# A decoder layer stack on one core: the beginning written out engine by engine, the scatter table's inputs spread out, and two of four chains moved by 6 and 12 slots

## The chip, the cores and the metric

The kernel runs on one core of one Trainium2 chip. The metric is the device time of one execution in microseconds (us). TensorE is PE in the profile (PEld its weight loads), VectorE is DVE, ScalarE is ACT, GpSimd is POOL, SyncE is SP. A "q" behind a name (SPq, POOLq, ACTq) marks the issuing of a DMA from that engine's queue.

## The reference

Three post-norm blocks in float32 on `x` of 4 batches × 256 rows × 256 columns. Cut to what matters:

```
w = codes * repeat(scales, 32, axis=0)                      # for q, k, v, o: 256x2048, 2048x256
q, k, v = x @ wq + bq, x @ wk + bk, x @ wv + bv             # 16 heads of 128
x = layernorm(x + (softmax(q k^T / sqrt(128)) v) @ wo + bo)
x = layernorm(x + down(silu(gate(x)) * up(x)))              # int8 SmoothQuant linears, own weights per batch
vals = top-2 mix over 8 experts of softmax(expert_atom_weights) @ atoms * sigmoid(importance)
x = layernorm(x + x @ W.T + segment_sum((x[:, cols] * vals).T, rows))   # 2048 scattered entries
```

## The kernel before

Each engine has its own instruction list, and the engines meet only at semaphores; every engine executes its list in order. No scheduler is involved: the order is the order in which the Python functions are called for each engine.

**Attention.** Four batches × 8 pairs of heads are 32 units; a unit has two steps, so there are `STEPS` = 64 steps, one head of one batch each. In step `n` PE turns the probabilities of `n` (`turn_probs`), projects q and k of step `n+3` (`project_qk`), half of a v (`project_v`), adds step `n-1` to the output (`project_out`), makes the scores of `n+2` (`scores`) and weighs the values of `n` (`weigh`). Every float32 product is made of three one-pass products (`three`, lines 658 to 660) of a high part and a low part: ACT rounds the high part out of PSUM (`high_*`), DVE subtracts it to get the low part (`low_*`). DVE takes row maxima (`maxima`), ACT exponentials, DVE the inverse sums, and POOL multiplies the probabilities by them (`normalise`).

**Weights.** A group `c` is 128×512 of one matrix (q, k, v, o of a pair in turn). SP loads its codes and its scales (`load_group`, one DMA and four), DVE multiplies them (`make`), ACT rounds (`high`), POOL subtracts (`lower`; group 1 is done by DVE). The codes and scales stand in `STAGES` = 3 buffers, so that the load of `c` waits for `lower(c - 3)`. The first three groups get their scales as 4 rows that PE spreads over the partitions with `blocks` (line 1011).

**The loop and its slots.** All engines run `for n in range(FIRST, STEPS + 1)` with `FIRST` = -3, and guards such as `0 <= n + 1 < STEPS` cut off what does not exist yet. Each step has `PER` = 6 slots, `s = 6 n + i`; `tail(s)` is called at each slot and does all work that is not attention: it stands there by a table of slot numbers. After the last step only `tail` runs, to `END`, slot 528.

**Work in the slots.** From slot 11 to 141 the sparse matrix of the last block is made: a table in HBM is filled with zeros by one DMA (`ZERO_AT`), importance and atoms are multiplied (line 949, 16 float32 products of 8 columns in four bursts from slot `ATOMS_MM`), entries at the same place are added (line 956, 16 float32 products with the 0/1 matrix `same`, in four bursts from slot `SAME_MM`), DVE finds duplicates (`earlier` line 1516, `dup` line 1520), and POOL scatters (`SCATTER_AT`, one per step). The table is then read back (`RAW_AT`) and split into high and low parts (`WALL_AT`).

**Chains.** The second block and the routing of batch `g` are a chain of small dependent steps, slot `CHAIN_AT[g] + t` with `t` from 0 to 103: `X1T` = 0 turns x1 on PE, `ROWS` = 12 turns the scaled rows (it waits for the `h` of the chain before), `ROWS2` = 54 to `DEQ2` = 72 are the second linear, `ADD2` = 74 to `NORM2` = 81 the norm, `X2T` = 84 and `GATE` = 90 and 93 the routing. The wide products of the last block (`FFN_AT`) follow by tables relative to `CHAIN_AT[3]`, and so does the end.

The lines that the text names are those of the profile of the kernel before; in the changed kernel they are higher (658 is 671 there, 503 is 513, 1321 is 1365, 1328 is 1372).

## Time and profile before

| | |
|---|---|
| median of 3 runs | 458.99 us (456.59 to 460.17) |
| the profiled execution | 458.85 us, its span 457.1 us |
| PE busy | 421.5 us, 92% |
| DVE, ACT, POOL busy | 341.2, 293.2, 250.7 us |
| granted TensorE clock, mean | 0.972 |
| step 0 to step 9 | 26.95 to 91.18 us |

The span goes from the first to the last instruction of the core; the time outside it, 1.75 us, is start and end of the execution. "Step n at t" means: PE begins `turn_probs(n)` at t. A row of the timeline has start, duration, engine, line, operation, output<-input, shape, count, and in brackets how long the engine sat idle before it and who released it. The granted clock is a share of 2.4 GHz, so 0.50 is 1.2 GHz.

### The profile page before, as it was taken

The numbers are of one execution on the slowest core, as the hardware profiler recorded it, in microseconds if no ns is written. First come the engines' busy times: TensorE is split into PE (matmuls) and PEld (weight loads), VectorE is DVE, ScalarE is ACT, GpSimd is POOL, SyncE is SP. The second block draws the span as 40 slices with busy tenths as digits, with TensorE's granted clock in tenths as the row PEclk, the third lists the DMA queues.
The fourth block names the chain that finished last, engine by engine and source line by source line (L and its number), as shares of the span: only waits on it lengthen the run. The fifth ranks groups of instructions, "written<-read, shape, count | busy, mean of one in ns | idle before, by whom it ended". The sixth has DMA issues, their size and how long they took to land.

```text
span 457.1 us, 9065 instructions
## 1 busy us (share of the span) xinstructions
PE 421.5 (92%) x3127; PEld 394.9 (86%) x3127; DVE 341.2 (75%) x792; ACT 293.2 (64%) x760; POOL 250.7 (55%) x326
## 2 busy tenths in 40 slices
PE   5779999899999999999999999999999987999684
PEld 2768999799999999999989999989899986787473
DVE  1376946988887876778879878799889875675766
ACT  2275534577777679987778778778769764453421
POOL 5184423499988776877445463055575432724333
PEclk9998979999999999999999999999999998999869
DMA  4517899345565666001333341026423000000011
GB/s 137 138 52 230 190 132 239 94 87 111 115 108 118 139 176 210 2 1 47 94 95 114 113 106 27 1 70 102 122 66 93 2 1 0 1 1 0 2 47 46
DMA packets 41171, 39.21 MB, mean 86 GB/s; under 512 B 7165, under 2 KB 39645, under 8 KB 40669
## 3 DMA queue, kind: packets, MB, share of 16 engines
q1 hardware_dynamic: 38120, 36.62, 33.2%
q0 software_dynamic: 2624, 1.72, 2.3%
q8 instruction: 25, 0.41, 0.4%
q10 hardware_dynamic: 380, 0.30, 0.2%
q14 instruction: 22, 0.17, 0.1%
HBM read 35.39 MB, written 3.22 MB: 84 GB/s over the span
## 4 chain that ended last, share of the span: by engine, by line
PE 59%; DVE 15%; ACT 9%; POOL 8%; issue 7%; DMA 1%; ACTq 0%; POOLq 0%; DVEq 0%
PE qk_ps L658 5%; PE qk_ps L660 4%; PE qk_ps L659 4%; PE ptp L717 4%; PE out_ps L658 3%; PE score L658 3%; PE score L659 3%; PE score L660 3%; PE o_ps L658 3%; PE o_ps L660 3%; PE o_ps L659 3%; PE out_ps L660 3%; PE out_ps L659 3%; PE v_ps L658 2%; PE v_ps L659 2%
## 5 line engine op out<-in xcount | busy, mean ns | idle before, releaser
L516 POOL TENSOR_SCALAR prob<-prob,rinv 128x256 f32<-128x256 f32 x128 | 82.2, 678 | 114.5 <-DVE rinv L1315 114.4
L503 POOL TENSOR_TENSOR w_lo<-code,w_hi 128x512 fp32r<-128x512 f32 x55 | 79.8, 1453 | 29.8 <-ACT w_hi L1060 29.5
L658 PE MATMUL qk_ps<-xt_hi,w_hi 128*128 128x256 f32 x256 | 79.4, 310 | 6.7 <-DVE qk_lo L1321 3.0
L1321 DVE SCALAR_TENSOR_TENSOR qk_lo<-qk_ps,bias,qk_hi 128x256 fp32r<-128x256 f32 x128 | 55.8, 477 | 24.7 <-ACT qk_hi L1091 24.2
L660 PE MATMUL qk_ps<-xt_hi,w_lo 128*128 128x256 f32 x256 | 73.5, 287 | 0.0
L659 PE MATMUL qk_ps<-xt_lo,w_hi 128*128 128x256 f32 x256 | 73.4, 287 | 0.0
L1099 ACT ACTIVATE o_hi<-o_ps,bias 128x256 fp32r<-128x256 f32 x64 | 30.5, 477 | 58.2 <-PE o_ps L660 58.0
L1081 ACT ACTIVATE prob<-score,negmax 128x256 f32<-128x256 f32 x128 | 59.9, 478 | 7.6 <-DVE negmax L1333 7.4
L1091 ACT ACTIVATE qk_hi<-qk_ps,bias 128x256 fp32r<-128x256 f32 x128 | 54.0, 477 | 14.9 <-PE qk_ps L660 14.7
L658 PEld LDWEIGHTS qk_ps<-xt_hi,w_hi 128*128 128x128 f32 x256 | 49.8, 194 | 8.3 <-DVE qk_lo L1321 4.0
L1333 DVE TENSOR_REDUCE negmax<-score 128x2 f32<-128x512 f32 x64 | 43.6, 682 | 10.6 <-PE score L660 10.0
L659 PEld LDWEIGHTS qk_ps<-xt_lo,w_hi 128*128 128x128 f32 x256 | 50.1, 196 | 0.0
L660 PEld LDWEIGHTS qk_ps<-xt_hi,w_lo 128*128 128x128 f32 x256 | 49.9, 195 | 0.0
L1311 DVE TENSOR_TENSOR pt_lo<-ptp,pt_hi 128x512 fp32r<-128x512 f32 x64 | 44.0, 687 | 3.0 <-ACT pt_hi L1074 1.0
L1060 ACT CAST w_hi<-code 128x512 fp32r<-128x512 f32 x56 | 35.0, 629 | 15.9 <-DVE code L1296 11.5
L658 PE MATMUL out_ps<-w_hi,o_hi 128*128 128x256 f32 x128 | 39.9, 312 | 3.9 <-DVE o_lo L1328 3.9
L1328 DVE SCALAR_TENSOR_TENSOR o_lo<-o_ps,bias,o_hi 128x256 fp32r<-128x256 f32 x64 | 30.7, 479 | 15.3 <-ACT o_hi L1099 15.0
L717 PE MATMUL ptp<-ident,prob 128*128 128x128 f32 x256 | 39.0, 275 | 2.4 <-POOL prob L516 2.3
L1074 ACT CAST pt_hi<-ptp 128x512 fp32r<-128x512 f32 x64 | 37.7, 588 | 2.6 <-PE ptp L717 2.5
L658 PE MATMUL score<-qk_hi 128*128 128x256 f32 x128 | 37.8, 295 | 0.0
L658 PE MATMUL v_ps<-w_hi,xt_hi 128*128 128x256 f32 x128 | 37.6, 294 | 0.0
L1296 DVE TENSOR_TENSOR code<-code,scal 128x512 f32<-128x512 f32 x40 | 33.2, 831 | 4.8 <-DMA scal<-in_L_attn_wo_scales 3.8
(302 smaller groups left out, 1288.2 us busy)
## 6 DMA issues: line engine op xcount, KB each, us to landing
code<-in_L_attn_wq_codes SPq DMA_DIRECT2D x14, 256.0 KB, 2.6
code<-in_L_attn_wv_codes SPq DMA_DIRECT2D x14, 256.0 KB, 2.6
code<-in_L_attn_wo_codes SPq DMA_DIRECT2D x14, 256.0 KB, 2.8
scal<-in_L_attn_wo_scales SPq DMA_DIRECT2D x56, 64.0 KB, 2.5
scal<-in_L_attn_wq_scales SPq DMA_DIRECT2D x52, 64.0 KB, 3.6
code<-in_L_attn_wk_codes SPq DMA_DIRECT2D x13, 256.0 KB, 2.7
scal<-in_L_attn_wk_scales SPq DMA_DIRECT2D x52, 64.0 KB, 3.7
scal<-in_L_attn_wv_scales SPq DMA_DIRECT2D x52, 64.0 KB, 3.4
```

Source lines behind the costliest of these rows:

```text
L503: pool.tensor_tensor(weights(c, w_lo_sb), code[c % STAGES][:, :], weights(c, w_hi_sb).bitcast(F32), ALU.subtract).then_inc(w_lo["pool"], 1)
L516: pool.tensor_scalar(prob[n % 2][:, q, :], prob[n % 2][:, q, :], rinv[n % 2][:, q:q + 1], 1.0, ALU.mult, ALU.mult).then_inc(prob_made, 1)
L658: pe.matmul(dst, lh, rh, start=start, stop=False)
L659: pe.matmul(dst, lh, rl, start=False, stop=False)
L660: return pe.matmul(dst, ll, rh, start=False, stop=stop)
L717: last = pe.transpose(ptp[:, k, q * P:(q + 1) * P], prob[n % 2][:, q, k * P:(k + 1) * P], ident[:, :])
L1074: act.copy(flat(pt_hi), flat(ptp)).then_inc(pt_high, 1)
L1081: last = act.activation(prob[n % 2][:, q, :], score[:, q, :], ACT.Exp, bias=negmax[n % 2][:, q:q + 1], accum_out=rowsum[n % 2][:, q:q + 1])
L1091: act.activation(qk_hi[n % 2][:, m, :], qk_ps[:, m, :], ACT.Identity, bias=bias[:, at:at + 1]).then_inc(qk_high, 1)
L1311: dve.tensor_tensor(flat(pt_lo), flat(ptp), flat(pt_hi).bitcast(F32), ALU.subtract).then_inc(pt_low, 1)
L1321: dve.scalar_tensor_tensor(qk_lo[n % 2][:, m, :], qk_ps[:, m, :], bias[:, at:at + 1], qk_hi[n % 2][:, m, :].bitcast(F32), ALU.add, ALU.sub ...
L1333: dve.tensor_reduce(negmax[n % 2][:, :], score[:, :, :], AX.X, ALU.max, negate=True).then_inc(max_made, 1)
```

## The change

1. **The beginning.** The steps -3 to -1 of the loop are gone. Each engine has their calls written out ahead of the loop in an order of its own; v of unit 0 is made whole there, and the first half of v of unit 1 stands at step 0 (before: at step 0 as well). q and k of step 1 go to the PSUM bank `ptp` instead of `qk_ps` (`qk_bank`), so that they need not wait for the reading of step 0. Batch 1's x is turned into `link_ps` instead of `ptp`.
2. **Filler.** Eleven transposes of the identity (`keep_busy`) stand on PE around `turn_x(0)`.
3. **Stages.** `STAGES` = 5; the three groups with spread scales are still three (`BLOCKED`). SP issues groups 3 to 7 at once ahead of its loop, and later groups one step earlier. Group 5 is lowered by DVE, groups 3 and 4 by POOL ahead of the loop, and `add_bias` stands behind the weights.
4. **Loads spread.** The zeros of the table go in eight DMAs, one every 5 slots from slot 8, instead of one at slot 12; the loads for the last blocks go from slot 24 to 60, x of batches 2 and 3 from 18 and 30 to 54 and 66; the index row is loaded a step sooner.
5. **Sums in one pass.** `same` is written in the one-pass format and multiplies `halves`, the high and low part of `scaled` side by side (16 columns); three small DVE operations more make and add them. Both sets of products go in eight bursts of two tiles instead of four of four; `SAME_MM` 34 → 36.
6. **Tables.** `CHAIN_AT` [190, 258, 326, 393] → [190, 252, 314, 393], `SCATTER_AT` 51 → 57, `RAW_AT` 144 → 150, `WALL_AT` 157 → 161. `tanh_t` shares the memory of `row`.

```diff
-STAGES = 3
+STAGES = 5
+BLOCKED = 3
-FIRST = -3
-    return FIRST - 1 if c < 3 else max(c - 5, -1) if c < 8 else c - 6 if c < 32 else c if c < 44 else c + 4
+    return -1 if c < 6 else c - 5 if c < 8 else c - 6 if c < 32 else c if c < 44 else c + 4
-    return "dve" if c == 1 else "pool"
+    return "dve" if c in (1, 5) else "pool"
-CHAIN_AT = [190, 258, 326, 393]
+CHAIN_AT = [190, 252, 314, 393]
-IDX_TURN, MIX_TURN, ATOMS_MM, SAME_MM = 15, 20, 24, 34
-ZERO_AT, FFN_IN = 12, 24
+IDX_TURN, MIX_TURN, ATOMS_MM, SAME_MM = 15, 20, 24, 36
+ZERO_AT, ZERO_BY, FFN_IN = 8, 5, 60
+X_IN = {2: 54, 3: 66}
-SCATTER_AT = 51
-RAW_AT = 144
-WALL_AT = 157
+SCATTER_AT = 57
+RAW_AT = 150
+WALL_AT = 161
+        halves = tenant(1, "halves", [P, NS_TILES, 2 * EXPERTS], F32R)
+        def qk_bank(n):
+            return ptp if n == 1 else qk_ps
...
+            for c in range(BLOCKED, 8):
+                load_group(sp, c)
-            for s in range(PER * FIRST, END):
+            for s in range(END):
-                    for c in range(STAGES, NG):
-                        if max(prep_step(c) - 2, FIRST) == n:
+                    for c in range(8, NG):
+                        if max(prep_step(c) - 3, 0) == n:
                             load_group(sp, c)
...
             lower(0)
             lower(2)
-            for n in range(FIRST, STEPS + 1):
+            lower(3)
+            normalise(0)
+            lower(4)
+            normalise(1)
+            for n in range(STEPS + 1):
...
                         if part8 == 0:
                             pe.wait_ge(scaled_made, 1)
-                        for t in range(4 * quarter, 4 * quarter + 4):
-                            last = pe.matmul(link_ps[:, t * EXPERTS:(t + 1) * EXPERTS], same[:, t, :],
-                                             scaled[:, t * EXPERTS:(t + 1) * EXPERTS], start=True, stop=True)
+                        for t in range(2 * part8, 2 * part8 + 2):
+                            last = pe.matmul(link_ps[:, 2 * t * EXPERTS:2 * (t + 1) * EXPERTS], same[:, t, :],
+                                             halves[:, t, :], start=True, stop=True)
...
+            def keep_busy(times):
+                for _ in range(times):
+                    pe.transpose(flat(v_ps)[:, 0:P], ident[:, :], ident[:, :])
             pe.wait_ge(consts, 2)
+            keep_busy(6)
             turn_x(0, flat(score))
+            keep_busy(5)
...
+            for n in range(2):
+                for m in range(2):
+                    project_qk(n, m)
+            scores(0)
+            turn_x(1, link_ps)
+            project_v(0, 0)
+            project_v(0, 1)
+            scores(1)
+            for m in range(2):
+                project_qk(2, m)
+            for n in range(STEPS + 1):
...
             dve.wait_ge(bias_ready, 1)
-            for n in range(FIRST, STEPS + 1):
-                if n == -1:
-                    low_x(1, flat(ptp))
+            low_qk(0)
+            make(3)
+            maxima(0)
+            low_qk(1)
+            inverse_sums(0)
+            make(4)
+            low_x(1, link_ps[:, :])
+            maxima(1)
+            low_v(0)
+            inverse_sums(1)
+            make(5)
+            low_qk(2)
+            lower(5)
+            for n in range(STEPS + 1):
```

The first place is POOL's beginning, behind its constants. `prob0<-prob0` is `normalise` of an even step, `xb<-xb,bo_row` is `add_bias`, `w_lo` is `lower`. Before:

```order
L503 TENSOR_TENSOR w_lo0<-code0,w_hi0 128x512 [waits w_hi,consts]
L503 TENSOR_TENSOR w_lo0<-code2,w_hi0 128x512 [waits w_hi]
L516 TENSOR_SCALAR prob0<-prob0,rinv0 128x256 [waits rinv_made]
L516 TENSOR_SCALAR prob0<-prob0,rinv0 128x256
L510 TENSOR_TENSOR xb0<-xb0,bo_row 128x512 [waits xt_turned,bo_in]
L503 TENSOR_TENSOR w_lo0<-code0,w_hi0 128x512 [waits w_hi]
L503 TENSOR_TENSOR w_lo1<-code1,w_hi1 128x512 [waits w_hi]
L516 TENSOR_SCALAR prob1<-prob1,rinv1 128x256 [waits rinv_made]
L516 TENSOR_SCALAR prob1<-prob1,rinv1 128x256
L510 TENSOR_TENSOR xb1<-xb1,bo_row 128x512 [waits xt_turned]
L503 TENSOR_TENSOR w_lo1<-code2,w_hi1 128x512 [waits w_hi]
```

The same stretch of POOL now:

```order
L513 TENSOR_TENSOR w_lo0<-code0,w_hi0 128x512 [waits w_hi,consts]
L513 TENSOR_TENSOR w_lo0<-code2,w_hi0 128x512 [waits w_hi]
L513 TENSOR_TENSOR w_lo0<-code3,w_hi0 128x512 [waits w_hi]
L526 TENSOR_SCALAR prob0<-prob0,rinv0 128x256 [waits rinv_made]
L526 TENSOR_SCALAR prob0<-prob0,rinv0 128x256
L513 TENSOR_TENSOR w_lo1<-code4,w_hi1 128x512 [waits w_hi]
L526 TENSOR_SCALAR prob1<-prob1,rinv1 128x256 [waits rinv_made]
L526 TENSOR_SCALAR prob1<-prob1,rinv1 128x256
L520 TENSOR_TENSOR xb0<-xb0,bo_row 128x512 [waits xt_turned,bo_in]
```

Group 3 and group 4 stand ahead of the probabilities of steps 0 and 1 respectively, group 5 has left POOL, and both `add_bias` stand behind `normalise(1)`.

The second place is DVE in the last steps of attention. `amax_w` and `inv_amax_w` are the weights' maxima for chain 3, `q_scale`, `q_inv` and `diag` the row scales of chain 2's second linear, `o_lo` the low part that PE's `project_out` waits for. Before, from the `o_lo` of the last step but one to that of the last:

```order
L1328 SCALAR_TENSOR_TENSOR o_lo<-o_ps,bias,o_hi 128x256 [waits o_high]
L1311 TENSOR_TENSOR pt_lo<-ptp,pt_hi 128x512 [waits pt_high]
L1364 TENSOR_REDUCE amax_w<-gu_t 128x2 [waits base_made,dw_t_made]
L1364 TENSOR_REDUCE amax_w<-dw_t 128x1
L1374 TENSOR_SCALAR amax_w<-amax_w 128x3 [waits dve_step]
L1375 RECIPROCAL inv_amax_w<-amax_w 128x3 [waits dve_step]
L1364 TENSOR_REDUCE q_scale<-out_ps1 128x4 [waits rows_turned]
L1398 TENSOR_SCALAR q_scale<-q_scale 128x4 [waits dve_step]
L1399 RECIPROCAL q_inv<-q_scale 128x4 [waits dve_step]
L1404 TENSOR_TENSOR diag<-ident,q_scale 128x256 [waits inv_made]
L1328 SCALAR_TENSOR_TENSOR o_lo<-o_ps,bias,o_hi 128x256 [waits o_high]
```

The same stretch now, and the two rows behind it:

```order
L1372 SCALAR_TENSOR_TENSOR o_lo<-o_ps,bias,o_hi 128x256 [waits o_high]
L1355 TENSOR_TENSOR pt_lo<-ptp,pt_hi 128x512 [waits pt_high]
L1372 SCALAR_TENSOR_TENSOR o_lo<-o_ps,bias,o_hi 128x256 [waits o_high]
L1462 SCALAR_TENSOR_TENSOR h_79<-out_ps1,q_scale,row 128x256 [waits row_made,product_made]
L1462 SCALAR_TENSOR_TENSOR h_79<-out_ps1,q_scale,row 128x256
```

The eight rows of chains 2 and 3 between the two `o_lo` have moved two steps up, and the `h` of chain 2 (`DEQ2`) stands right behind the last `o_lo`.

## Rows read from the trace of the kernel before

**Rows 1.** Windows: length, busy us (count) by engine, granted clock, DMA share, GB/s.

```profile
36.00:38.00 2.00, 2.00 (x9) 1.48 (x8) 0.88 (x3) 1.47 (x4) 0.00 (x0) 0.50 0.62 200
59.00:66.00 7.00, 7.00 (x34) 6.75 (x34) 3.09 (x3) 0.36 (x1) 1.27 (x1) 0.51 1.09 128
383.50:386.50 3.00, 3.00 (x13) 2.81 (x13) 1.44 (x5) 0.99 (x2) 0.58 (x2) 0.50 0.00 0
```

**Rows 2.** Timeline of PE: starts of steps 0, 1, 2, 9 and 10.

```profile
26.95 0.60 PE L717 MATMUL ptp<-ident,prob 128*128 128x128 f32 x4
31.58 0.66 PE L717 MATMUL ptp<-ident,prob 128*128 128x128 f32 x4
40.90 0.60 PE L717 MATMUL ptp<-ident,prob 128*128 128x128 f32 x4
...
91.18 0.66 PE L717 MATMUL ptp<-ident,prob 128*128 128x128 f32 x4 [0.36 <-POOL prob L516]
95.98 0.60 PE L717 MATMUL ptp<-ident,prob 128*128 128x128 f32 x4
```

**Rows 3.** Timeline of PE in the beginning.

```profile
16.98 0.58 PE L658 MATMUL qk_ps<-xt_hi,w_hi 128*128 128x256 f32 x1 [1.92 <-DVE qk_lo L1321]
17.36 0.42 PE L659 MATMUL qk_ps<-xt_lo,w_hi 128*128 128x256 f32 x1
17.58 0.42 PE L660 MATMUL qk_ps<-xt_hi,w_lo 128*128 128x256 f32 x1
...
34.08 0.36 PE L658 MATMUL qk_ps<-xt_hi,w_hi 128*128 128x256 f32 x1 [1.85 <-POOL w_lo L503]
...
37.14 1.77 PE L742 MATMUL out_ps<-xb,ident 128*128 128x512 f32 x2
```

**Rows 4.** Timeline of POOL, 27.5 to 34 us.

```profile
27.62 2.55 POOL L503 TENSOR_TENSOR w_lo<-code,w_hi 128x512 fp32r<-128x512 f32 x2
30.15 1.38 POOL L516 TENSOR_SCALAR prob<-prob,rinv 128x256 f32<-128x256 f32 x2
31.49 1.27 POOL L510 TENSOR_TENSOR xb<-xb,bo_row 128x512 f32<-128x512 f32 x1
32.72 1.27 POOL L503 TENSOR_TENSOR w_lo<-code,w_hi 128x512 fp32r<-128x512 f32 x1
```

**Rows 5.** A row of the page's costliest groups: busy us, mean ns, idle before.

```profile
L1321 DVE SCALAR_TENSOR_TENSOR qk_lo<-qk_ps,bias,qk_hi 128x256 fp32r<-128x256 f32 x128 | 55.8, 477 | 24.7 <-ACT qk_hi L1091 24.2
```

**Rows 6.** The tile `link`: durations in ns, min/median/max; two records per product.

```profile
L949 PE MATMUL link<-mix_t,atoms_imp x32: 252/253/380, 53.7 to 61.1; 64*128 64x8 f32 x32
L956 PE MATMUL link<-scaled,same x32: 171/256/256, 69.0 to 74.9; 128*128 128x8 f32 x32
```

**Rows 7.** Timelines of PE and DVE around the products of lines 949 and 956.

```profile
53.72 1.06 PE L949 MATMUL link<-mix_t,atoms_imp 64*128 64x8 f32 x8
59.59 1.87 PE L949 MATMUL link<-mix_t,atoms_imp 64*128 64x8 f32 x8
77.90 1.94 DVE L1516 TENSOR_TENSOR earlier<-same,before 128x1024 f32<-128x1024 f32 x1
85.37 0.66 PE L717 MATMUL ptp<-ident,prob 128*128 128x128 f32 x4 [1.74 <-POOL prob L516]
```

**Rows 8.** Waits of PE, 360 to 400 us: in total, times, longest; then DVE's timeline.

```profile
PE out_ps L658 <- DVE o_lo L1328: 3.7, 3, 2.2
PE out_ps L884 <- ACT x L1153: 0.8, 1, 0.8
...
381.18 0.66 DVE L1364 TENSOR_REDUCE q_scale<-out_ps 128x4 f32<-128x512 f32 x1
382.64 0.48 DVE L1328 SCALAR_TENSOR_TENSOR o_lo<-o_ps,bias,o_hi 128x256 fp32r<-128x256 f32 x1
```

**Rows 9.** Timelines of PE and DVE at the end of chain 0's second linear.

```profile
268.15 0.39 PE L872 MATMUL out_ps<-q_t 128*128 128x256 bf16 x2
270.57 0.86 DVE L1418 SCALAR_TENSOR_TENSOR h<-out_ps,q_scale,row 128x256 f32<-128x256 f32 x2
```

More of the change, by code:

```diff
@@ L73, in groups_at @@
 def groups_at(n):
-    return [c for c in range(3, NG) if prep_step(c) == n]
+    return [c for c in range(6, NG) if prep_step(c) == n]
 def lowered_by(c):
-    return "dve" if c == 1 else "pool"
+    return "dve" if c in (1, 5) else "pool"
 def count_by(who, c):
@@ L379, in load_group @@
                 rows = scales[g].rearrange("(k b) f -> b k f", k=KT)[:, :, pair * 256:(pair + 1) * 256]
-            if c < STAGES:
+            if c < BLOCKED:
                 eng.dma_start(block_rows[:, k, :].rearrange("b (k f) -> b k f", k=2), rows).then_inc(blocks_in, 16)
             eng.dma_start(code[k][:, :].rearrange("p (k f) -> p k f", k=2), src).then_inc(w_in[k], 16)
-            for b in range(4) if c >= STAGES else []:
+            for b in range(4) if c >= BLOCKED else []:
                 eng.dma_start(scal[k][b * BLK:(b + 1) * BLK, :].rearrange("p (k f) -> p k f", k=2),
@@ L682, in project_qk @@
                 for k in range(KT):
-                    last = three(qk_ps[:, m, :], hi[:, m, k, par * P:(par + 1) * P], lo[:, m, k, par * P:(par + 1) * P],
+                    last = three(qk_bank(n)[:, m, :], hi[:, m, k, par * P:(par + 1) * P], lo[:, m, k, par * P:(par + 1) * P],
                                  xt_hi[b % 2][:, k, :], xt_lo[b % 2][:, k, :], k == 0, k == KT - 1)
@@ L1090, in high_qk @@
                     at = m * HEADS + head_of(n)
-                    act.activation(qk_hi[n % 2][:, m, :], qk_ps[:, m, :], ACT.Identity,
+                    act.activation(qk_hi[n % 2][:, m, :], qk_bank(n)[:, m, :], ACT.Identity,
                                    bias=bias[:, at:at + 1]).then_inc(qk_high, 1)
@@ L1251, in _ @@
             high(2)
-            for n in range(FIRST, STEPS + 1):
-                if n == -1:
-                    high_x(1, flat(ptp))
-                if 0 <= n < STEPS:
+            high_qk(0)
+            high_qk(1)
+            high(3)
+            exponentials(0)
+            high_x(1, link_ps[:, :])
+            high(4)
+            high_v(0)
+            exponentials(1)
+            high_qk(2)
+            high(5)
+            for n in range(STEPS + 1):
+                if n < STEPS:
                     high_probs(n)
                 tail(PER * n)
-                if 0 <= n + 1 < STEPS:
+                if 2 <= n + 1 < STEPS:
                     exponentials(n + 1)
@@ L1515, in tail @@
                         dve.wait_ge(masks, 3)
-                        then(dve.tensor_tensor(earlier[:, tiles, :], same[:, tiles, :],
+                        then(dve.tensor_tensor(earlier[:, tiles, :], same[:, tiles, :].bitcast(F32),
                                                before[:, :].unsqueeze(1).broadcast_to([P, 8, P]), ALU.mult))
```

122 lines of the change are left out of this document (67 added, 55 removed).

## The prediction

> **What bounds the kernel now.** I read the windows first, then PE's timeline from step to step, then what ended PE's waits. PE is busy for 92% of the span, and between steps 9 and 10 nothing is missing: 4.80 us for 36 products and four transposes [rows 2]. So a saving has to come from places where PE waits or runs slowly. There are two. The beginning: steps 0 to 9 last 64.2 us where nine steps of 4.80 would be 43.2 [rows 2]; the rest is extra products (lines 742, 930 to 956), waits, and a granted clock of 0.50 at 36 to 38 us and 0.51 at 59 to 66 us [rows 1]. The end: between 360 and 400 us PE waits 3.7 us for `o_lo` and 0.8 us for chain 2's x2 [rows 8], and the clock is at 0.50 again at 383.5 to 386.5 [rows 1].
>
> **The written-out beginning.** Up to 16.98 us PE makes q and k of step 0 and then idles 1.92 us, since step 1 must write the bank that ACT and DVE are still reading [rows 3]. With `ptp` for step 1 its twelve products follow at once, from about 15.1 (16.98 - 1.92, the end of step 0's) at 0.21 apart, which is 1.2 GHz (17.36 and 17.58 [rows 3]): done at 17.7. Scores of step 0 follow, to 18.8. Then DVE's own list is the longest: two `negmax`, three `make`, `qk_lo` twice two, `xt_lo`, `v_lo`. These eight of 512 or 2×256 columns cost 0.6 to 0.9 us each (a `qk_lo` is 0.477, two to a step [rows 5]), 6.2 together, and 0.7 us are lost once to ACT's exponentials: 25.7. Step 3's q and k wait for that (they overwrite `qk_ps`), while step 0's probabilities and half of v are done before it, in PE's idle time. From 25.7: q and k 1.44 (12 at 0.12), scores 0.72, weighing 0.72, so step 1 begins at 28.6 instead of 31.58 [rows 2].
>
> Step 1 to 2 took 9.32 us [rows 2]. The reason stands in POOL's rows: `lower` twice from 27.62, probabilities, `add_bias` from 31.49, and only then `lower(5)`, 32.72 to 34.0, for which PE idles 1.85 us and after which the clock falls [rows 3, 4, 1]. In the new order group 5 is lowered by DVE right behind `qk_lo` of step 2, at about 26.3, groups 3 and 4 come to POOL while it had been idle, and nothing stands between `lower` and its use. Codes and scales for them are issued at 4 to 18 us, ahead of need. So step 1 takes 4.80 plus the residual product: 1.77 us at half clock [rows 3], 0.8 at full. Step 2 begins at 34.3 instead of 40.90: **6.6 us**. Bounds: 4 if ACT and DVE meet worse than I laid them out, 8 if better.
>
> `keep_busy`: the first six transposes run while x is on its way, cost nothing. The five behind may push the first spread product back by up to 0.4 us, but step 0's first product waits for `w_lo` of DVE; I take 0. What they give is a rival, below; the sum has nothing for them.
>
> **Products of the sparse matrix.** Line 949 runs 16 products in four bursts, 1.06 us each, and in the fourth the clock is down: 1.87 us [rows 7]; the granted clock is 0.51 for the 7 us around it [rows 1]. PE had no idle time before, only bursts of 8-column products that took about as long as the attention work between them. In eight bursts of half the length the same work is spread over eight slots and each burst is half as long as the work beside it. I expect the clock to stay: 7 us × 0.49 = **3.4 us**; bounds 0 and 3.4. Line 956: 32 records become 16; a record is 0.13 us (1.06/8 for the like product [rows 7], medians of 253 and 256 ns [rows 6]); up to 2.1, I take **1.8 us**, lower bound 0 if one record of 16 columns is as slow as two of 8. Against it: eight more changes between attention and burst at 0.1 each (0.36 after a break against 0.28, the difference [rows 3] shows in part): **+0.8**. Three more small DVE operations between `scaled` and the sums, and two at their end, hidden in PE's work by slots of distance; but `earlier` and `dup` then meet in steps 7 and 8, and DVE is what stalled step 8: an `earlier` takes 1.94 us, and PE waits 1.74 us for the probabilities behind it [rows 7]. That stall I keep, and add **0.6** for the operations. Steps 2 to 9: 50.3 - 3.4 - 1.8 + 0.8 + 0.6 = 46.5, so step 9 begins at 80.8 instead of 91.18: **10.4 us** in all.
>
> **Loads.** The DMA share is 1.09 at 59 to 66 us [rows 1], with the zeros, weights, x and the last block's inputs at once, but PE was full at that time, so taking the zeros apart gains nothing by itself. It is what lets the earlier steps be denser: after it, the same weights and zeros must come in 80 us and not in 91. Five stages give each group one more step of lead. Cost nothing, with a rival.
>
> **Chains.** Chain 1 moves exactly one step, chain 2 exactly two, so each of their instructions keeps its place within a step. Work on PE is the same; only idle time can be saved. In the last steps PE has no projections, so its own chain (turn, `pt_lo`, weigh, `o_lo`) sets the pace, and DVE has chain 2's `q_scale` to `diag` (381.18 to 382.64) in front of the last `o_lo` [rows 8]. These move two steps up, under the cover of projections, and the list shows nothing between the last two `o_lo` but `pt_lo`. Of 3.7 + 0.8 us of waits I take 3.6 as gone, the rest being the latency of steps without projections; what is late next is POOL, which adds x to chain 2's `h` shortly before chain 3's norm. The clock fell behind the longest of these waits: 3 us at half [rows 1], of 1.5 us I take 0.8. Together **4.4 us**; bounds 0 and 7. Chain 3's own latency at the end stays.
>
> Chains 0 and 1, and 1 and 2, now overlap longer. `ROWS` of a chain came 8 slots behind the `DEQ2` whose `h` it waits for, now 2. The second product begins at 268.15 and `h` is done by 271.4 [rows 9], 3.3 us later; PE reaches `ROWS` 4 slots behind that product, 24 products and four transposes, also 3.3 us. So a wait of 0 to 1 us at two places: **+0.6**, with the thicker DVE lists; bounds -1 and 3. `WALL_AT` comes two slots nearer to the last scatter, on engines with slack: 0.
>
> **Sum**, against the profiled execution's own 458.85 us (the median is 458.99): 458.85 - 10.4 - 4.4 + 0.6 = **444.6 us**, 3.1% faster.
>
> **Rivals.**
> (a) *The clock rises early.* If the eleven transposes and the spread products let the clock be at 2.4 GHz when step 0's projections start, 24 products at 0.12 instead of 0.21 save 2.2 us, all on the path to `qk_lo`: 442.4. For it: PE would be busy nearly all the time from 1.6 us. Against: before, it was nearly all busy from 3.9 to 15 us as well, and the products at 17.4 are still 0.21 apart [rows 3]. In the Trainium skill, page "TensorE: Matmul & The Clock Gate", "Part 4: PE-mode transpose" says that transpose mode doesn't count as PE-busy in the same way; by that rule the filler gains nothing, and the time is 444.6 or up to 0.4 above it. No row of before holds transposes alone.
> (b) *Given back.* The bursts still pull the clock down once (+3.4), DVE stalls steps 7 and 8 once more as it did step 8 (+1.74 [rows 7]), since it holds nearly as much work as before in 10 us less, and half of the end's gain is lost to POOL (+2.2): 452.0.
> (c) *DMA sets the pace.* With shares of 1.09 [rows 1] already, weights come late in steps 3 to 8 and `make` waits; step 9 stays near 91 us: 455.0, the early gain gone.
> (d) *Slower: the bursts keep the clock down.* They now reach over slots 24 to 43, some 23 us of PE's time, instead of 24 to 37. If the clock, once fallen, stays at 1.2 GHz until the last of them, all of this doubles nearly as the fourth burst did (1.87 against 1.06 [rows 7]): +23 us, 467. It decides for slower once the low stretch costs more than 14.2 us, that is over 28 us on the clock at half rate. Against it: bursts of 956, no shorter, at 69 to 75 us ran at full clock (171 to 256 ns [rows 6]).
>
> **How the numbers follow.** 444.6 as laid out 0.52; (a) 0.15; (b) 0.22; (c) 0.07; (d) 0.04. About 1% (4.6 us) is what a measurement of this kernel can tell. (a), the forecast and (b) are faster by more: 0.88 with the worst of (b) taken off; within 1%: (c) and that rest, 0.08; slower 0.04. The range runs from 438, where the best bounds of beginning and end come together (8 + 3.4 + 2.1 and 7, with nothing lost), to 453, just over (b): it leaves out (c), (d) and the edges, some 0.2.
>
> **What would show it.** Step 1 near 28.6, step 2 near 34.3, step 9 near 80.8 us. The first projections 0.21 apart (0.12: rival a). Granted clock 1.00 through the bursts of eight (else b or d). `make` with no wait on `scal` (else c). No wait of PE on `o_lo` above 1 us after step 61, and PE's waits on `ROWS` under 1 us. Wrong would be the forecast above all if PE idles somewhere in steps 2 to 9 behind DVE, or if chain 3, unmoved, has a later start than the shorter steps allow.

## The result, and the profile after

The changed kernel takes **453.61 us** (median of 11 executions, 452.38 to 455.72) against 459.76 (456.59 to 460.81) for the kernel before on the same chip: a ratio of 0.9887, 95% interval 0.9861 to 0.9912. That is faster by 1.1%, not by 3.1%, and 0.6 us outside the forecast's range. The profiled execution took 452.78 us with a span of 451.0 (before: 458.85 and 457.1), so the spans differ by as much as the times, 6.1 us.

PE's timeline first: the starts of steps 0, 1, 2, 9, 10 and 11, then of 50, 61, 62 and 63, and the turn of chain 3's x. The line 717 of before is 735 now.

```profile
20.75 0.49 PE L735 MATMUL ptp<-ident,prob 128*128 128x128 f32 x3
25.73 0.49 PE L735 MATMUL ptp<-ident,prob 128*128 128x128 f32 x3
31.63 0.60 PE L735 MATMUL ptp<-ident,prob 128*128 128x128 f32 x4
78.57 0.66 PE L735 MATMUL ptp<-ident,prob 128*128 128x128 f32 x4 [0.90 <-POOL prob L526]
86.40 0.49 PE L735 MATMUL ptp<-ident,prob 128*128 128x128 f32 x3
91.14 0.60 PE L735 MATMUL ptp<-ident,prob 128*128 128x128 f32 x4
...
300.00 0.49 PE L735 MATMUL ptp<-ident,prob 128*128 128x128 f32 x3
363.30 0.49 PE L735 MATMUL ptp<-ident,prob 128*128 128x128 f32 x3
367.72 0.49 PE L735 MATMUL ptp<-ident,prob 128*128 128x128 f32 x3
374.17 0.60 PE L735 MATMUL ptp<-ident,prob 128*128 128x128 f32 x4
384.25 0.44 PE L815 MATMUL v_ps<-ident,x 128*128 128x128 f32 x2 [1.15 <-ACT x L1189]
```

Against [rows 2] step 2 is 9.3 us sooner and step 9 12.6. Then 3 us are lost at once: step 9 itself lasts 7.83 us where [rows 2] has 4.80 between steps 9 and 10. At step 11 (before: 100.74) 9.6 us are left. The same reading of the kernel before gives 306.48 for step 50, 376.82 for step 63, 389.23 for the turn of chain 3's x: the lead is 6.5 us at step 50, only 2.65 at step 63, then 5.0, and 6.1 at the end. So the beginning gave about what was forecast, and the rest of the lead was lost where the moved chains were to add to it.

The windows of the new kernel (columns as in [rows 1]):

```profile
50.00:60.00 10.00, 9.85 (x75) 8.96 (x73) 6.34 (x11) 4.33 (x12) 2.74 (x4) 1.00 0.92 160
70.00:80.00 10.00, 7.46 (x55) 6.38 (x54) 9.76 (x18) 4.81 (x12) 4.38 (x6) 1.00 0.38 88
80.50:83.50 3.00, 2.78 (x13) 2.81 (x14) 2.41 (x6) 1.02 (x4) 0.97 (x2) 0.50 0.66 190
370.50:373.50 3.00, 2.62 (x12) 2.62 (x13) 1.41 (x4) 0.99 (x4) 1.03 (x2) 0.50 0.00 0
```

The granted clock is full through the products of line 967 (949 before), which lie at 44.4 to 55.4 us. At 70 to 80 us PE is busy for 7.46 us of 10 and DVE for 9.76: DVE sets the pace there, and the clock is at 0.50 behind it. That fall isn't part of every profile: of the nine with this stall of DVE six have it and three keep 1.00 there (after_again, c2_late and no_fill, below). Step 9 then lasts 6.53 us instead of 7.83, so the fall costs 1.3 us. DVE's timeline from 75.7 us:

```profile
75.72 1.21 DVE L1572 TENSOR_REDUCE dup<-earlier 128x8 f32<-128x1024 f32 x1
...
77.64 0.17 DVE L1574 CAST idx_f<-spare_i 128x16 f32<-128x16 int32 x1
77.84 0.25 DVE L1575 TENSOR_TENSOR idx_f<-idx_f,place_f 128x16 f32<-128x16 f32 x1
78.12 0.42 DVE L1576 TENSOR_TENSOR idx_f<-idx_f,dup 128x16 f32<-128x16 f32 x1
78.58 1.21 DVE L1577 TENSOR_TENSOR place<-place_f,idx_f 128x16 uint32<-128x16 f32 x1
79.71 0.86 DVE L1365 SCALAR_TENSOR_TENSOR qk_lo<-qk_ps,bias,qk_hi 128x256 fp32r<-128x256 f32 x2
```

and POOL's beside it:

```profile
77.23 1.29 POOL L526 TENSOR_SCALAR prob<-prob,rinv 128x256 f32<-128x256 f32 x2 [5.38 <-DVE rinv L1359]
78.49 1.27 POOL L513 TENSOR_TENSOR w_lo<-code,w_hi 128x512 fp32r<-128x512 f32 x1
```

`place` has 16 columns, as the two rows ahead of it, and takes 1.21 us: it ends at 79.79, just behind POOL's `w_lo` (79.76). `qk_lo` stands behind it, and PE waits for `qk_lo`. PE's waits between 20 and 110 us, and between 360 and 400 (those answer to [rows 8]):

```profile
PE qk_ps L671 <- DVE qk_lo L1365: 2.4, 3, 1.5
PE ptp L735 <- POOL prob L526: 0.9, 1, 0.9
...
PE out_ps L671 <- DVE o_lo L1372: 3.9, 3, 2.6
PE out_ps L855 <- ACT q_t L1176: 1.4, 1, 1.4
PE v_ps L815 <- ACT x L1189: 1.1, 1, 1.1
```

The wait for `o_lo` was to go; it is 3.9 us instead of 3.7, the longest 2.6 instead of 2.2. DVE's list in front of that `o_lo`:

```profile
366.36 0.69 DVE L1408 TENSOR_REDUCE amax_w<-gu_t 128x2 f32<-128x512 f32 x1
...
367.70 0.66 DVE L1408 TENSOR_REDUCE q_scale<-out_ps 128x4 f32<-128x512 f32 x1
...
370.35 0.48 DVE L1372 SCALAR_TENSOR_TENSOR o_lo<-o_ps,bias,o_hi 128x256 fp32r<-128x256 f32 x1
```

The eight rows left the last step and stand in DVE's list of step 61, at 366.36 to 369.23; then come `v_lo` and `negmax`, and only then the `o_lo` of step 61, for which PE waits in step 62 (367.72 to 374.17). PE's last projection of q and k is issued in step 60 and its last half of a v in step 61, so step 62 has no more cover than step 63, the last one.

The tile `link` (to compare with [rows 6]):

```profile
L967 PE MATMUL link<-mix_t,atoms_imp x32: 252/253/273, 44.4 to 55.4; 64*128 64x8 f32 x32
L974 PE MATMUL link<-halves,same x16: 172/256/277, 60.2 to 67.3; 128*128 128x16 f32 x16
```

A record of 16 columns takes what one of 8 did (median 256 ns), and there are half as many.

### The profile page after: what moved, and what is told of

It reads as the page before. It is cut to its first block, busy times and chain, and to the rows that moved or that the text cites. A ratio compares the mean times of both kernels' runs of the same rounds, so it can differ in the third digit from the quotient of the medians.

```text
span 451.0 us, 9063 instructions
## 1 busy us (share of the span) xinstructions
PE 416.9 (92%) x3122; PEld 391.1 (87%) x3122; DVE 344.5 (76%) x796; ACT 293.2 (65%) x760; POOL 247.5 (55%) x325
## 4 chain that ended last, share of the span: by engine, by line
PE 60%; DVE 21%; ACT 9%; issue 5%; POOL 3%; DMA 1%; POOLq 0%; ACTq 0%; DVEq 0%
PE qk_ps L671 5%; PE qk_ps L673 4%; PE qk_ps L672 4%; PE ptp L735 4%; PE out_ps L671 3%; DVE qk_lo L1365 3%; PE o_ps L671 3%; PE score L671 3%; PE o_ps L673 3%; PE o_ps L672 3%; PE score L672 3%; PE score L673 3%; ACT prob L1117 3%; PE out_ps L673 3%; PE out_ps L672 3%
## 5 line engine op out<-in xcount | busy, mean ns | idle before, releaser
L526 POOL TENSOR_SCALAR prob<-prob,rinv 128x256 f32<-128x256 f32 x128 | 79.7, 645 | 112.9 <-DVE rinv L1359 112.8
L513 POOL TENSOR_TENSOR w_lo<-code,w_hi 128x512 fp32r<-128x512 f32 x54 | 77.8, 1442 | 26.7 <-ACT w_hi L1096 26.5
L671 PE MATMUL qk_ps<-xt_hi,w_hi 128*128 128x256 f32 x252 | 78.3, 311 | 4.5 <-DVE qk_lo L1365 3.2
L673 PE MATMUL qk_ps<-xt_hi,w_lo 128*128 128x256 f32 x252 | 72.3, 287 | 0.0
L672 PE MATMUL qk_ps<-xt_lo,w_hi 128*128 128x256 f32 x252 | 72.2, 286 | 0.0
L1135 ACT ACTIVATE o_hi<-o_ps,bias 128x256 fp32r<-128x256 f32 x64 | 30.5, 477 | 59.1 <-PE o_ps L673 58.9
L1377 DVE TENSOR_REDUCE negmax<-score 128x2 f32<-128x512 f32 x64 | 43.6, 681 | 10.5 <-PE score L673 10.4
L671 PE MATMUL o_ps<-pt_hi,v_hi 128*128 128x256 f32 x128 | 36.9, 288 | 0.0
```

Of the source, the lines that this page charges most:

```text
L513: pool.tensor_tensor(weights(c, w_lo_sb), code[c % STAGES][:, :], weights(c, w_hi_sb).bitcast(F32), ALU.subtract).then_inc(w_lo["pool"], 1)
L526: pool.tensor_scalar(prob[n % 2][:, q, :], prob[n % 2][:, q, :], rinv[n % 2][:, q:q + 1], 1.0, ALU.mult, ALU.mult).then_inc(prob_made, 1)
L671: pe.matmul(dst, lh, rh, start=start, stop=False)
L672: pe.matmul(dst, lh, rl, start=False, stop=False)
L673: return pe.matmul(dst, ll, rh, start=False, stop=stop)
L1377: dve.tensor_reduce(negmax[n % 2][:, :], score[:, :, :], AX.X, ALU.max, negate=True).then_inc(max_made, 1)
```

## The experiments

Two theories stood for the shortfall: that the moved chains cost instead of giving (with what the beginning gave as forecast), or that the beginning's lead is lost by itself later, wherever the chains stand. Steps are named by PE's turn of the probabilities; "from 33 to 63" is the time between the starts of these steps.

### Chains put back, and moved alone

```diff
 c_back        (on the changed kernel)   CHAIN_AT = [190, 258, 326, 393]
 c1_only       (on the changed kernel)   CHAIN_AT = [190, 252, 326, 393]
 c2_six        (on the changed kernel)   CHAIN_AT = [190, 258, 320, 393]
 before_moved  (on the kernel before)    CHAIN_AT = [190, 252, 314, 393]
```

> The changed kernel with the chains where they were (CHAIN_AT 190, 258, 326, 393), all else as changed. Theory M (the moved chains cost): the lead over the kernel before was 9.6 us at step 11 and 2.7 at step 63, so without the move more of it should reach the end: about 450 to 451 us, ratio 0.980 to 0.983, and step 63 at least 6 us ahead of before. Theory F (the forecast's: the moves gain, and the lead was lost in steps 33 to 63 for other reasons, such as the later reading of the table): 454 to 458 us, ratio 0.990 to 0.998.

> Only chain 1 is moved (252), chain 2 stands at 326. Theory M: between the changed kernel and the one with both back, 451 to 453; if the cost sits in the two-slot distance at the join of chains 0 and 1 (a wait of 0.9 us) this one carries about 1 us of it. Theory F: 454 to 456.

> Chain 1 back at 258, chain 2 moved by 6 slots only (320), so that the eight DVE rows of its row scales stand one step before the last instead of two. Theory M with the cost in the last steps: if their place among steps 60 to 63 decides, this differs from both back by 1 us or more, 449 to 453. Theory F: half the gain of moving chain 2 remains, so faster than both back by 1 to 2 us.

> The kernel before with only the chains moved (190, 252, 314, 393). Theory M: slower than before by 2 to 4 us, ratio 1.004 to 1.009. Theory F: faster by 3 to 4.5 us, ratio 0.990 to 0.993, with no wait on o_lo above 1 us after step 61.

All on one chip, kernel before 457.61 us. c_back: 450.99 us, ratio 0.9864 (0.9821 to 0.9906). c1_only: 452.4, 0.9893 (0.9846 to 0.9939). c2_six: 451.6, 0.9876 (0.9833 to 0.9919). before_moved: 461.44, 1.0107 (1.0062 to 1.0152).

The moves by themselves, on a kernel without any of the rest, make it slower by 1.07%, with an interval that excludes no change. On the changed kernel putting them back gives 2.6 us by the medians, but these intervals overlap. The profiles agree better with each other: from 33 to 63 the kernel before takes 168.23 us and before_moved 174.15; c_back 168.61 and the changed kernel 174.54. So 5.9 us are lost there in both pairs. Part of it is work that came in from behind: 2.9 us are regained after step 63 in the one pair and 2.7 in the other, which leaves a cost of 3.0 and 3.2 us. The spans are only 2.4 us apart (459.5 and 457.1) in the one pair and 1.2 in the other (451.0 and 449.8), because the kernels with moved chains happened to be ahead at step 33 already, by 0.5 and 2.0 us. c1_only and c2_six lie between and can't be told apart. The second theory falls: with the chains back, the lead over the kernel before is 6.9 us at step 33 and still 6.6 at step 63. The places: steps 61 and 62 take 4.42 and 6.45 us instead of c_back's 3.84 and 3.62, and step 49 takes 8.20 instead of 6.85. That is 3.4 and 1.35 us more; a difference of single steps also holds the work that moved into or out of them. PE's timeline in step 49, of the changed kernel and then of c_back:

```profile
296.92 1.10 PE L760 MATMUL out_ps<-xb,ident 128*128 128x512 f32 x2 [1.93 <-ACT x L1189]
```

```profile
296.87 1.10 PE L760 MATMUL out_ps<-xb,ident 128*128 128x512 f32 x2 [0.57 <-ACT x L1189]
```

The wait is the difference (1.93 us and 0.57), and ACT's timeline in the changed kernel shows what stands ahead of that `x`:

```profile
292.83 0.42 ACT L1237 ACTIVATE row<-h 128x256 f32<-128x256 f32 x1 [2.05 <-DVE h L1462]
...
295.27 0.58 ACT L1242 COPY gu_t<-link 128x512 f32<-128x512 f32 x1
295.73 1.04 ACT L1189 ACTIVATE x<-out_ps,shift,rstd 128x256 f32<-128x256 f32 x2
```

PE comes to step 49 1.3 us sooner than in c_back (291.80 and 293.10), but ACT has idled 2.05 us for chain 1's `h`, which now stands in this step, and has `gu_t` ahead of `x` as well. It begins `x` at 295.73, in c_back at 295.70: the lead is gone.

### Chain 2 later

This edit and those of the next four sections are made on c_back.

```diff
-CHAIN_AT = [190, 258, 326, 393]
+CHAIN_AT = [190, 258, 332, 393]
```

> Chain 1 stands where before had it and chain 2 six slots later (332 in place of 326), so that its eight DVE rows of q_scale to diag fall into the step behind attention's last but one. The opposite direction to the change. Theory A (these rows cost where they stand in front of an o_lo, and cost least behind the last): steps 61 to 63 without a wait on o_lo over 1 us, 448 to 450. Theory B (chain 2's own length then holds back chain 3 and the end): x of chain 3 is turned later, 452 to 455.

454.9 us (452.6 to 457.88), ratio 0.992 (0.9891 to 0.995). PE's waits for `o_lo` did fall, from 3.7 to 1.6 us, the longest to 0.8, but other waits came: 2.8 us for `x` of ACT ahead of chain 3's turn, 1.2 for `row`, 0.8 for `v_lo`. So `o_lo` alone is not the price of the end. For chain 2, 332 is worse than 326 (c_back: 450.39 to 451.59 us); 320 (c2_six) can't be told from 326, and 314 was run only with chain 1 moved as well.

### DVE's rows in steps 7 and 8

```diff
-                for half, at in ((0, SAME_MM + 6), (1, SAME_MM + 10)):
+                for half, at, dup_at in ((0, 30, 33), (1, 37, 40)):
...
-                    if s == at + 2:
+                    if s == dup_at:
...
-                if s == SAME_MM + 14:
+                if s == SAME_MM + 12:
```

> The chains stand where c_back has them. DVE's two halves of earlier and dup move from slots 42 to 48 to slots 30 to 40, and place from slot 50 to 48; no operation is left out. Theory A (DVE's load in steps 7 and 8 is what stretches steps 8 and 9 to 7.4 and 7.8 us and lets the clock fall at 82 us): steps 8 and 9 take 5 to 5.5 us each, the clock stays at 1.00 from 20 to 300 us, step 11 begins 4 to 6 us sooner than c_back's 93.3, total 445 to 448. Theory B (DVE is full from step 2 to step 9, so that the work only stalls PE earlier): step 11 within 1 us of 93.3, total 450 to 452.

447.5 us (446.5 to 447.86), ratio 0.9757 (0.9716 to 0.9798). Starts of steps 8 to 10, and the windows:

```profile
73.35 0.60 PE L735 MATMUL ptp<-ident,prob 128*128 128x128 f32 x4
78.11 0.60 PE L735 MATMUL ptp<-ident,prob 128*128 128x128 f32 x4
82.86 0.60 PE L735 MATMUL ptp<-ident,prob 128*128 128x128 f32 x4
```

```profile
70.00:80.00 10.00, 10.00 (x87) 10.00 (x86) 8.77 (x22) 7.42 (x22) 5.12 (x6) 1.00 0.66 108
80.00:90.00 10.00, 10.00 (x87) 10.00 (x86) 7.76 (x18) 7.54 (x22) 8.59 (x8) 1.00 0.76 196
```

Steps 8 and 9 take 4.76 and 4.75 us instead of c_back's 7.44 and 7.84, and PE is never idle. Step 11 begins at 87.61 instead of 93.28: 5.7 us, of which the total keeps 3.5. At step 63 there are still 5.3; 1.5 are lost before chain 3's x is turned (377.65 and 381.50), where the granted clock of dups_early is 0.50 at 372.3 to 375.7 us and c_back's profile has no fall. The DVE rows had room in steps 5 and 6: step 6 takes 6.87 us instead of 6.72.

### The four small rows only

```diff
-                if s == SAME_MM + 14:
+                if s == SAME_MM + 17:
```

> As c_back, but DVE's four small rows that make place stand behind qk_lo and negmax of step 8 instead of ahead of them; earlier and dup stay where the change has them. In c_back the last three take 0.25, 0.42 and 1.21 us and end together with POOL's prob and w_lo, where the same rows took 0.17 to 0.18 us with POOL idle (best). Theory A (a DVE row of two SBUF inputs waits for POOL's running one, and qk_lo waits behind it): place takes about 0.2 us, PE's wait of 1.5 us for qk_lo falls below 0.7, step 9 takes 6.0 to 6.5 us instead of 7.83, total 1 to 2 us below c_back, 449 to 450. Theory B (place's own conversion is slow, or DVE is late in any case from the dups): place takes 1.2 us at its new place, or steps 8 and 9 keep 7.4 and 7.8 us, 450.5 to 451.5.

449.34 us (448.92 to 450.13), ratio 0.9821 (0.9784 to 0.9858). DVE's timeline, then POOL's:

```profile
79.27 0.87 DVE L1365 SCALAR_TENSOR_TENSOR qk_lo<-qk_ps,bias,qk_hi 128x256 fp32r<-128x256 f32 x2
80.06 0.68 DVE L1377 TENSOR_REDUCE negmax<-score 128x2 f32<-128x512 f32 x1
80.66 0.78 DVE L1574 CAST idx_f<-spare_i 128x16 f32<-128x16 int32 x1
...
81.89 0.17 DVE L1577 TENSOR_TENSOR place<-place_f,idx_f 128x16 uint32<-128x16 f32 x1
```

```profile
80.12 1.28 POOL L513 TENSOR_TENSOR w_lo<-code,w_hi 128x512 fp32r<-128x512 f32 x1
```

`place` takes 0.17 us. Now it is the cast that runs long, 0.78 us, and again it ends (81.44) just behind POOL's `w_lo` (81.40), while `qk_lo` and `negmax`, which read PSUM, ran beside POOL undisturbed. So it is not the operation but what POOL does beside it. Step 9 takes 4.80 us instead of 7.84, step 8 stays at 7.45: the dups' share. Of the 3.0 us in step 9 1.7 are the four rows (6.53 in the three profiles with the stall at full clock), and 1.3 the fall of the clock that c_back's profile has at 82.4 to 85.8 us and this one has not. The first theory is shown in the rows; for the total the two intervals overlap.

### Four bursts

```diff
-                    if s == ATOMS_MM + part8:
+                    if s == ATOMS_MM + part8 and part8 < 4:
...
-                        for t in range(2 * part8, 2 * part8 + 2):
+                        for t in range(4 * part8, 4 * part8 + 4):
...
-                    dve.wait_ge(deltas_made, 8)
+                    dve.wait_ge(deltas_made, 4)
```

> The chains stand where c_back has them; the sixteen products with atoms are issued in four bursts of four tiles in slots 24 to 27, as before the change, and the one-pass sums keep their eight bursts. Theory A (the length of a burst decides over the clock, as predicted: 3.4 us): the granted clock falls to 0.50 around 45 to 55 us, 3 us slower at step 9, then up to 2 us of it absorbed since DVE, not PE, sets steps 8 and 9: 452.5 to 454. Theory B (the clock fell before for another reason, the wait ahead of the fourth burst or the stretch before it): clock 1.00 there, 450.5 to 451.5.

454.57 us (448.71 to 455.51), ratio 0.9852 (0.9763 to 0.9942). Window, and PE's third and fourth burst:

```profile
52.00:58.00 6.00, 6.00 (x28) 5.75 (x28) 2.68 (x3) 0.00 (x0) 1.15 (x1) 0.50 1.08 174
```

```profile
50.34 1.06 PE L967 MATMUL link<-mix_t,atoms_imp 64*128 64x8 f32 x8
52.71 1.87 PE L967 MATMUL link<-mix_t,atoms_imp 64*128 64x8 f32 x8
```

The clock fell at 51.6 us, behind the third burst as in the kernel before, with no wait of PE ahead of it. Step 4 takes 12.45 us instead of 9.1, but step 5 takes 4.75 instead of 6.21, since four of the eight short bursts stand there: steps 4 and 5 together take 17.20 us and 15.32, so the eight bursts gain 1.9 us. The clock itself is worth more: 6.8 us at half are 3.4 at most. The four additional breaks take about 1.2 of it back. By c_back's timeline a burst of four records takes 0.54 us to the next product and one of eight, at full clock, 0.98, and the products on either side of a burst take 0.22 and 0.21 us instead of 0.12: about 0.3 us for a break. The spans are 3.0 us apart (452.8 and 449.8), but 1.1 of it comes behind step 63, where the clock falls once more in four_bursts (379.3 to 382.7 us) and not in c_back. So short bursts keep the clock, and are worth 1.9 us. One of the executions took 448.71 us at a mean granted clock of 0.986 where the others have 0.968 to 0.972, so the fall seems not to come every time.

### Without the filler

```diff
-            keep_busy(6)
...
-            keep_busy(5)
```

> The chains stand where c_back has them, and the eleven filler transposes of keep_busy are left out; nothing else differs. It prices the filler. Theory A (the filler is worth nothing, since in the profile of c_back the clock rose only at 17.6 us, as before): within 0.5 us of c_back's 451.0, that is 450.5 to 451.5, first projection at or before c_back's, clock rising at 14 to 22 us. Theory B (the filler lifts the clock in most executions, as in the profile of the changed kernel, where it was full from 5.2 to 8.6 us and again from 15.4): 1 to 2.6 us slower, 452 to 453.6, clock rising after 20 us.

449.78 us (448.98 to 452.74), ratio 0.9824 (0.9768 to 0.988): not slower than c_back, and by the profile PE's first projection comes at 11.38 us instead of 11.69, step 0 0.7 us sooner. (Its profile has no fall of the clock in step 9 where c_back's has one, which is 1.3 us of the difference between the profiles.) The changed kernel again, for a second profile:

> The changed kernel itself once more, with the same filler, for a second profile and beside the others on one chip. Theory A (what the filler does to the clock differs from execution to execution): in this profile the clock rises once at 14 to 18 us and step 0 begins at 22.3 to 23.0, not at 20.75 as in the first; 452 to 454.5. Theory B (the filler lifts the clock in this kernel each time, and c_back's chains took that away by chance): full from about 5 us again, step 0 at 20.8.

454.17 us (453.43 to 455.26), ratio 0.9907 (0.9883 to 0.9931). PE in its beginning, and the same two rows of the first profile of the changed kernel:

```profile
4.58 1.27 PE L1027 MATMUL v_ps<-ident 128*128 128x128 f32 x5
5.96 2.04 PE L1036 MATMUL link<-block_rows,blocks 4*128 4x512 f32 x2
```

```profile
4.62 0.98 PE L1027 MATMUL v_ps<-ident 128*128 128x128 f32 x5
5.53 1.12 PE L1036 MATMUL link<-block_rows,blocks 4*128 4x512 f32 x2
```

In the first profile the clock rose at 5.2 us, behind transposes only, and the spread products ran at full rate; it fell back at 8.6. In the second it rose at 16.4, and step 0 began at 22.50 instead of 20.75. Of ten profiles of kernels with the filler two had the early rise (the first, and after_maxima_late), the others rose at 14.6 to 17.6 us, those without filler at 15.5 to 17.1. The second profile's step 9 begins at 80.34 and its step 11 at 91.62: of the first one's lead of 1.75 us 0.5 is left there, as its clock fell in step 9 and the second's did not, and at step 33 both are at 199.6 to 199.7.

### All together, and the price of one pass

best is c_back with dups_early's slots and no filler. best_two_pass has in it the edit below; DVE's four small rows that split `scaled` and add the two sums become one copy, and `same` is float32 again:

```diff
-                            last = pe.matmul(link_ps[:, 2 * t * EXPERTS:2 * (t + 1) * EXPERTS], same[:, t, :],
-                                             halves[:, t, :], start=True, stop=True)
+                            last = pe.matmul(link_ps[:, t * EXPERTS:(t + 1) * EXPERTS], same[:, t, :],
+                                             scaled[:, t * EXPERTS:(t + 1) * EXPERTS], start=True, stop=True)
```

> The chains as in c_back, earlier, dup and place in the slots of dups_early, and no filler transposes, all together. If the three gains add (c_back 2.6 us against the changed kernel, dups_early 3.5 us and no_fill 1.2 us against c_back): 446 to 447. If the filler costs nothing and its 1.2 us was scatter between executions: 447.5 as dups_early.

> As best, but the sums over equal indices are float32 products of scaled again, 32 records of 8 columns in two passes, still in eight bursts, and DVE's operations that split scaled and add the two sums are gone (four small ones). It prices the one-pass sums where nothing of DVE covers them. Theory A (predicted): 1.8 us slower than best between steps 6 and 9, or up to 2.1. Theory B (a record of 16 columns costs the same as two of 8, or the time lies beside other waits): within 0.5 us of best.

best: 446.46 us (445.86 to 446.77), ratio 0.9737 (0.969 to 0.9784). best_two_pass: 446.87 (445.95 to 447.74), 0.9744 (0.9694 to 0.9794). In the profiles steps 6 and 7 take 7.64 and 5.64 us with two passes against 6.89 and 5.19: 1.2 us for 16 records less, net of those rows, and the spans differ by 0.9. By the times the two can't be told apart.

### DVE's rows in the last steps

```diff
 best_dw:
-GU_NEXT, DW_NEXT = 42, 52
+GU_NEXT, DW_NEXT = 42, 50
 best_maxima_late (12) and after_maxima_late (24, on the changed kernel):
-                    if t == DW_NEXT + 2 and g + 1 < B:
+                    if t == DW_NEXT + (12 if g == B - 2 else 2) and g + 1 < B:
```

> As best, but the weights of the second linear of the next chain are turned two slots sooner (50 in place of 52), and with them DVE's four rows of amax_w: of the eight rows that stand in front of the last o_lo, four leave. Theory A (the pile-up in front of the last o_lo costs its length): PE's wait of 2.2 us for o_lo falls to 1 us or less, 1 to 1.4 us faster than best. Theory B (in the steps without projections PE waits in any case for the chain turn, pt_lo, weigh, o_hi, o_lo): the wait falls but the end moves by less than 0.5 us.

> As best, but DVE's four rows of amax_w and inv_amax_w for chain 3 (2.1 us from the first's start to the next row's) move from in front of q_scale and the last o_lo to behind the statistics of the last x1, where DVE has been idle for 3.5 us; PE's, ACT's and POOL's orders stay. best_dw had moved them by two slots over no other DVE row, so it changed nothing in front of the last o_lo. Theory A (what stands in DVE's list in front of an o_lo in the last steps costs its own length up to the wait): PE's wait of 2.2 us for the last o_lo falls to 0.8 to 1.2 us, total 1 to 1.5 us below best, 445.0 to 445.5. Theory B (the last o_lo is held by ACT or by the transposes ahead): wait over 1.8 us, total as best.

> The changed kernel with the same four rows moved from step 61 to behind the statistics of the last x1. In it all eight rows of chains 2 and 3 stand in front of v_lo, negmax and o_lo of step 61, behind which PE waits 2.57 us and the clock falls. Theory A (the moved rows cost their length there too): that wait falls to 1.2 us or less, steps 61 and 62 take 1.2 us less together, and without the fall of the clock 1.5 us more come back: 451 to 452.5. Theory B (the moved chains cost elsewhere, in PE's order): within 0.5 us of after_again, 453.7 to 454.7.

best_dw: 446.37 us, ratio 0.9737 (0.9688 to 0.9787), longest wait for `o_lo` still 2.2 us. It settles nothing, as the slots it moved the rows over hold no other DVE row. best_maxima_late: **443.89 us** (443.5 to 444.22), 0.9706 (0.9665 to 0.9746). after_maxima_late: 453.3 (450.7 to 454.9), 0.991 (0.9875 to 0.9945). PE's waits between 360 and 400 us in best, then in best_maxima_late:

```profile
PE out_ps L671 <- DVE o_lo L1370: 3.7, 3, 2.2
```

```profile
PE out_ps L671 <- DVE o_lo L1370: 2.6, 3, 1.3
```

In the changed kernel it falls from 2.6 to 1.3 as well. The turn of chain 3's x comes at 374.54 us instead of 377.02, 2.5 us sooner, more than the 1 to 1.5 expected. The granted clock stayed full there, while in best it is 0.50 from 371.3 to 374.7 us. That the shorter wait is what kept it is not shown: best_dw, with the wait of 2.2 us, kept it as well and has the turn at 376.18, 0.8 us before best, and so did c_back and c1_only; the other seven profiles with that wait have the fall, and neither of the two with a wait of 1.3 has it. In after_maxima_late that turn is 1.5 us sooner than in after_again (383.06 and 384.59) and the total 0.9 by the medians; its executions scatter by 4 us, so this pair shows the wait and the turn, not the total.

best_maxima_late is the fastest: 2.9% faster than the kernel before, where the change brought 1.1%. Its interval overlaps that of best, and the spans are 2.5 us apart (442.5 and 445.0).

## Why the prediction was wrong

The sign was right, and the sum (444.6 us) missed by 9.0 us, or by 8.2 against the profiled execution. By the timelines of the first profile: 0.8 us at step 11, 0.6 between steps 11 and 33, and 6.7 behind step 33, where 2.9 were lost and 3.8 were to be gained (the last 0.1 is rounding).

**The step that failed: "These move two steps up, under the cover of projections".** The eight rows came to step 61, and PE waits for that step's `o_lo` in step 62, which has no projection. It waits longer than it had for the last `o_lo` (2.6 against 2.2 us), the sum of these waits went from 3.7 to 3.9 us where 3.6 were to go, and the clock falls there as it did before (0.50 at 370.5 to 373.5 us). The order showed the rows out of the way of the last `o_lo`; which step they had gone to had to be laid beside the last `project_qk`. after_maxima_late shows half of them to cost 1.3 us of PE's wait. Moving chain 1 and 2 was to save 4.4 us and cost 0.6; before_moved shows it to cost: 3.0 us behind step 33 by the profiles, 4.9 by the ratio (0.0107 times 458), 2.4 by the spans. The waits at the joins, 0 to 1 us each, were as said: 0.9 us for `h` at one. What was not laid out is the rest of the overlap: 1.4 us for `q_t` in step 63 (0.2 before) and the 1.93 us for `x` in step 49 (0.57 in c_back), behind ACT's own wait of 2.05 us for chain 1's `h`. That is a wait at a join too, but on ACT and not on PE, where alone the forecast had looked. How much of the total each of these is wasn't separated; step 49 is 1.35 us longer than in c_back, steps 61 and 62 are 3.4 us longer.

**The beginning: nearly the right sum, from other parts, and so partly by luck.** Step 2 was forecast at 34.3 us and came at 31.63 and 33.37 in the two profiles; the second has the clock of the forecast, so the written-out order gave 0.9 us more than laid out (though the DVE rows added up there as eight are nine by their own list). In neither profile did `make` wait for scales, and the DMA share of 0.92 at 50 to 60 us held nothing up: rival (c) is out. The clock stayed full through all bursts, so (d) is out. But the 3.4 us for it came with a price that was too small: the eight bursts of line 967 gain 1.9 us over four, as a break costs about 0.3 us and not 0.1. One pass gave 1.2, not 1.8, inside its bounds. Step 9 came at 78.57 and 80.34 against 80.8. But **the 0.6 us for DVE in steps 7 and 8, with the old stall kept, was far too small**: steps 8 and 9 together take 15.3 us in the first profile where dups_early makes them 9.5, and half of that shows only in step 9, behind the mark on which the forecast looked. Of these 5.8 us place_late gives back 3.0 in step 9, 1.3 of them the clock that fell, and dups_early the rest in step 8. The kernel before had such a stall too, so against it the lead at step 11 was still 9.1 to 9.6 us of the 10.4.

**The rivals.** (a), an early clock, came in two of ten profiles and not as described: it rose ahead of the spread products and was down again at the first projection, whose products are 0.21 us apart as before. The Trainium skill, page "TensorE: Matmul & The Clock Gate", "Part 4: PE-mode transpose", says that transposes don't count as PE-busy in the same way. Eight of the ten profiles agree, with no rise before 14.6 us; the two in which the clock rose at 5.2 and 5.4 us, when PE had done nothing but transposes, do not. Either way no worth of the filler shows in the total: no_fill isn't slower than c_back. (b), given back, at 452.0 us was the nearest in time and right in that DVE stalls steps 7 and 8 and the end's gain goes, but it had the clock falling in the bursts, which it did not, and half of the end's gain kept, of which nothing was. It deserved more than 0.22, and the place for its last term was DVE's list and not POOL's.

## What to carry to other kernels

A row that moves "under cover" needs the cover named at its new place: lay the engine's list of the new step beside what PE has to do there, for each step up to the last. Half of the stall behind the full DVE showed a step later than the work that filled it, so a forecast has to be marked behind the stall, not in it. Small DVE operations just ahead of the one that PE waits for can cost more than their length once a long POOL instruction runs beside them; behind it they cost PE nothing here (step 9 at 4.80 us). And where the clock falls in some executions and not in others, two profiles differ by 1 to 1.5 us at that place whatever the edit: compare them place by place, next to the granted clock of each.
